# Second attention of a two-layer block: GpSimd instead of VectorE scales the second mixing's weights by the inverse row sums

## The chip, the cores and the metric

The kernel runs on one core of one Trainium2 chip. The metric is the time of one execution on the device in microseconds (us), the median of several. A change of about 1%, 30 us, is what a measurement of this kernel can tell from none.

## The reference

Two layers over a tensor of 2 x 1024 x 128 (batches, tokens, channels), each an attention times a gated feed-forward part, added to the input. The change is in the attention of the second layer, with 16 heads of 64, 4 memory keys and a mixing of the heads before and after the softmax:

```python
dots = jnp.einsum('bhid,bhjd->bhij', q, k) * QK_SCALE
dots = jnp.einsum('hg,bgij->bhij', W_pre_th, dots)
dots = jnp.where(causal[None, None], mask_value, dots)
top = jax.lax.top_k(dots, TOPK)[0]          # TOPK = 64
vk = top[..., -1:]
dots = jnp.where(dots < vk, mask_value, dots)
attn = jax.nn.softmax(dots, axis=-1)
attn = jnp.einsum('hg,bgij->bhij', W_post_th, attn)
out = jnp.einsum('bhij,bhjd->bhid', attn, v)
```

## The kernel before

The program is written engine by engine; each engine runs its own list in order, and semaphores (`wait_ge`, `then_inc`) tie them. A loop runs over the two batches. Within a batch the second attention handles *units* of 8 queries by 16 heads, which fill 128 partitions, with the keys along the free axis. Two units (`j` = 0, 1) make a *pair* `p`; there are 64 pairs. Pair `p` sees `wide(p)` = 4 + 16 (p + 1) keys, so 20 keys in the first and 1028 in the last. Over 512 keys a pair is mixed in two pieces per unit (`cuts`).

All engines run `for i in range(-3, PR)`, a pipeline in which one turn holds steps of several pairs:

- TensorE: `scores` (products of queries and keys, `pa`), `blend` (first mixing into `pb`, with `kron_pre`), `back` (second mixing: `pc` <- `ex`, `mix`; it waits for `p_ready`; it turns the keys to the partitions at once), `weigh` (times the values, after each 8 pairs).
- VectorE: `prepare(i+3)` (moves `pb` to `xs`, row maxima, a sample of high values), `count(i+2)` (one count of values above a bound, waits for `moved[0]`), and for pair `i` `mask`, `sift`, `choose`, `keep`. `keep` zeroes the weights that are not kept in `ex`, sums the rows into `sc`, takes their reciprocal `rec` and makes the second mixing's weights `mix` = `kron_post` * `rec`, one of 128x128 for each unit, which TensorE takes as its moving operand.
- ScalarE: `count` 0, 2 and 3 and `count4` (sign counts with a bound, into `signs`, `last`), `exps`, `back` (copies `pc` to `aT`), `stage` (copies `pa` out), `gather`.
- GpSimd: from the counts it moves the bound of the search, in series of small instructions on 128x2: `move0` to `move3`; `start` and `finish` stand between them. Pairs 12 to 63 (`SOUGHT`) are searched; the pairs before are cut with eight rounds of maxima on VectorE (`rounds`), or need no cut.
- SyncE: the scores travel through DRAM (`dots_dram`), from which `dots` is read.

GpSimd's turn of the pipeline and its first move, and ScalarE's turn, in which `count(i + 1, 3, 1)` stands behind the first copy:

```python
for i in range(-3, PR):        # GpSimd
    move3(i + 1)
    move1(i + 2)
    start(i + 3)
    finish(i + 1)
    move2(i + 2)
    move0(i + 3)
...
count(i + 1, 3, 0)             # ScalarE
...
back(i - 1, 0, 0, 1)
count(i + 1, 3, 1)
back(i - 1, 0, 1, 2)
```

In the rows, `bound<-sample,tmp` is the last instruction of `move0`, `off<-signs` of L1408 the first of `move3`, that of L1396 the first of `move2`, `last` of L1420 the first of `finish`; `junk` are sign counts, `below` is `count4`, `xs<-pb` is `prepare` with its first and `xs<-pb,rm` with its second piece, `wk<-xs,bound` is `count` on VectorE, `wk<-below,xs` is `mask`.

Of the kernel before, what the change touches and what calls it, by code (L numbers as in the profile page):

```python
# [23 lines left out]
ALU = mybir.AluOpType  # L24
# [14 lines left out]
def program(nc, A, out, debug=None):  # L39
# [18 lines left out]
    with ExitStack() as top:  # L58
        def sb(name, shape, dt=F32, ctx=top, side="left"):
            return ctx.enter_context(nc.sbuf_tensor(name, shape, dt, side=side))  # L60
# [4 lines left out]
        def sem(name, ctx=top):  # L65
            return ctx.enter_context(nc.semaphore(name))
# [9 lines left out]
        kron_post = sb("kron_post", [P, H, IL])  # L76
# [9 lines left out]
        with ExitStack() as ctx:  # L86
# [46 lines left out]
            turned = sem("turned", ctx)  # L133
# [178 lines left out]
        def at_least(eng, s, value):  # L312

            if not isinstance(value, int) or value > 0:
                eng.wait_ge(s, value)

        def fresh(ctx, *names):

            sems = [sem(n, ctx) for n in names]
            with nc.Block() as reset:  # L320
                @reset.gpsimd
                def _(pool):
                    for s in sems:
                        pool.sem_clear(s)
            return sems

        with nc.Fori(0, B) as batch, ExitStack() as per_batch:
# [5 lines left out]
            with ExitStack() as layer0:  # L333
# [143 lines left out]
                with ExitStack() as ctx:  # L477
# [6 lines left out]
                    rec = sb("rec", [P, 4], ctx=ctx)  # L484
# [655 lines left out]
            def copies_of(s):  # L1140

                whole = [k for k, rows in key_blocks(s) if rows == P]
                part = [[k] for k, rows in key_blocks(s) if rows != P]
                return part[:1] + [whole[i:i + 4] for i in range(0, len(whole), 4)] + part[1:]
# [6 lines left out]
            n_copies = [len(copies_of(s)) for s in range(G)]  # L1151
# [7 lines left out]
            PS = PR // G  # L1159
# [13 lines left out]
            def wide(p):  # L1173

                return MEM + 2 * IL * (p + 1)
# [15 lines left out]
            def sought(p):  # L1191

                return 2 * (p - SOUGHT[0])
# [13 lines left out]
            def copies_to(t):  # L1207

                return sum(n_copies[e // UT] for e in range(t)) + t // UT
# [6 lines left out]
            with ExitStack() as ctx:  # L1216
# [28 lines left out]
                rec = sb("rec1", [P, 2], ctx=ctx)  # L1245
                mix = sb("mix", [P, 2, P], ctx=ctx)
# [2 lines left out]
                pc = ps("pc2", [P, 2, 512], ctx)  # L1249
                (slot0, slot1, q_in0, q_in1, in0, in1, in2, qk_ready, staged, mixed, xs_ready, sampled, start_ready,  # L1250
                 moved0, moved1, moved2, moved3, seen0, seen1, seen2, seen3, seen4, left_ready, pool_step, ex_ready, ex_zero, step,
                 masked, p_ready, turned, at_ready, out_saved, outside_ready, outside_sum) = fresh(
                    ctx, "slot0", "slot1", "q_in0", "q_in1", "dots_in0", "dots_in1", "dots_in2", "qk_ready", "staged",
                    "mixed", "xs_ready", "sampled", "start_ready", "moved0", "moved1", "moved2", "moved3",
                    "seen0", "seen1", "seen2", "seen3",
                    "seen4", "left_ready", "pool_step", "ex_ready", "ex_zero", "dve_chain", "masked", "p_ready",
                    "turned2", "at_ready", "out_saved", "outside_ready", "outside_sum")
                slot_saved = (slot0, slot1)
                q_in = (q_in0, q_in1)
# [3 lines left out]
                with nc.Block() as block:  # L1263
# [61 lines left out]
                    def _(pool):  # L1325
                        n = [0]

                        def link(ins):

                            n[0] += 1  # L1330
                            ins.then_inc(pool_step, 1)
                            pool.wait_ge(pool_step, n[0])
# [24 lines left out]
                        def shift(p, k, by, base):  # L1357

                            q = p % 4
                            link(nc.gpsimd.tensor_tensor(tmp[:, 2], by, slope[:, q], ALU.mult))  # L1360
                            nc.gpsimd.tensor_tensor(bound[:, q], base, tmp[:, 2], ALU.add).then_inc(moved[k], 1)  # L1361
                            pool.wait_ge(moved[k], p - SOUGHT[0] + 1)

                        def move0(p):

                            if p not in SOUGHT:
                                return
                            q, w = p % 4, wide(p)
                            pool.wait_ge(seen0, sought(p) + 2)
                            gap = 2 * TARGET - w  # L1370
                            nc.gpsimd.tensor_scalar(tmp[:, 0], signs[:, q], gap, BEND0 / (4 * BEND1 * GROW),
                                                    ALU.add, ALU.mult)
                            link(nc.gpsimd.tensor_scalar(tmp[:, 1], signs[:, q], gap + 2 * TARGET / BEND0,
                                                         2 * FLOOR0 * TARGET / BEND0, ALU.add, ALU.max))
                            link(nc.gpsimd.tensor_tensor(off[:, q, 0], tmp[:, 0], tmp[:, 1], ALU.mult))
                            shift(p, 0, off[:, q, 0], sample[:, q, :, 7])

                        def move1(p):

                            if p not in SOUGHT:  # L1380
                                return
                            q = p % 4
                            pool.wait_ge(seen1, sought(p) + 2)
                            link(nc.gpsimd.tensor_scalar(tmp[:, 0], signs[:, q], TARGET / BEND1, FLOOR1 * TARGET / BEND1,
                                                         ALU.add, ALU.max))
                            link(nc.gpsimd.tensor_tensor(off[:, q, 1], tmp[:, 0], signs[:, q], ALU.mult))
                            grow(q, 1)
                            shift(p, 1, off[:, q, 1], bound[:, q])
# [12 lines left out]
                        def move3(p):  # L1401

                            if p not in SOUGHT:
                                return
                            q, w = p % 4, wide(p)
                            unit = GROW * GROW * TARGET / BEND1
                            pool.wait_ge(seen3, sought(p) + 2)
                            link(nc.gpsimd.tensor_scalar(off[:, q, 1], signs[:, q], 2 * TARGET - w, 0.5 * unit,  # L1408
                                                         ALU.add, ALU.mult))
                            nc.gpsimd.tensor_scalar(tmp[:, 3], off[:, q, 1], SLACK * unit, -SLACK * unit, ALU.min, ALU.max)  # L1410
                            grow(q, 1)
                            link(nc.gpsimd.tensor_tensor(tmp[:, 3], off[:, q, 1], tmp[:, 3], ALU.subtract))
                            shift(p, 3, tmp[:, 3], bound[:, q])

                        def finish(p):

                            if p not in SOUGHT:
# [5 lines left out]
                            nc.gpsimd.tensor_scalar(left[:, p, :], left[:, p, :], ROUND, None, ALU.subtract  # L1423
                                                    ).then_inc(left_ready, 1)

                        nc.gpsimd.memset(ex[:], 0.0).then_inc(ex_zero, 1)
                        for i in range(-3, PR):
                            move3(i + 1)
                            move1(i + 2)
                            start(i + 3)  # L1430
                            finish(i + 1)
                            move2(i + 2)
                            move0(i + 3)

                    @block.tensor
                    def _(pe):
# [203 lines left out]
                    def _(dve):  # L1640
                        n = [0]

                        def do(ins):
                            n[0] += 1
                            return ins.then_inc(step, 1)

                        def done(back=0):

                            at_least(dve, step, n[0] - back)
# [96 lines left out]
                        def keep(p, limit):  # L1746

                            w = wide(p)
                            for j in range(2):
                                dve.wait_ge(ex_ready, 2 * p + j + 1)  # L1750
                                done(1)
                                do(nc.vector.scalar_tensor_tensor(ex[:, p % 2, j, 0:w], xs[:, p % 4, j, 0:w], limit[j],  # L1752
                                                                  ex[:, p % 2, j, 0:w], ALU.is_ge, ALU.mult,
                                                                  accum_out=sc[:, j:j + 1]))
                            done()
                            do(nc.vector.reciprocal(rec[:], sc[:]))
                            done()
                            for j in range(2):
                                t = 2 * p + j
                                if p > 0:  # L1760
                                    dve.wait_ge(turned, copies_to(t - 2) + n_copies[(p - 1) // PS])
                                nc.vector.tensor_scalar(mix[:, j, :], kron_post[:].rearrange("p h i -> p (h i)"),  # L1762
                                                        rec[:, j:j + 1], None, ALU.mult).then_inc(p_ready, 1)

                        for i in range(-3, PR):
                            prepare(i + 3, 0, 1)
# [55 lines left out]
            with ExitStack() as ctx:  # L1822
# [9 lines left out]
                mix = sb("again_mix", [P, 2, P], ctx=ctx)  # L1832
# [390 lines left out]
```

## Time and profile before

| | |
|---|---|
| median of 3 runs | 3021.35 us (3017.48 to 3045.21) |
| profiled execution | 3034.58 us, its span 3032.9 us |
| busy: TensorE, VectorE, ScalarE, GpSimd | 73%, 67%, 56%, 30% of the span |
| granted TensorE clock, mean | 0.813 |

The span runs from the first instruction to the last of one profiled execution; its own time is that of the same execution. An engine's busy share counts its instructions, not its waits. "PE" is TensorE, "PEld" its loading of weights, "DVE" VectorE, "ACT" ScalarE, "POOL" GpSimd. A row in order of time gives the start and the length in us, the engine, the line, what is written and read, and in brackets how long the engine had been idle and what ended that.

### The profile page before, as it was taken

To read this page: it belongs to the slowest core of one execution; us is meant where nothing else is said; L and a number is where in the kernel's file an instruction comes from. 1 tells how busy PE (TensorE), PEld (TensorE's weight loads), DVE (VectorE), ACT (ScalarE), POOL (GpSimd) and SP (SyncE) were. 2 spreads that over 40 slices of the span, in tenths; PEclk is the share of its full clock that TensorE was granted. 3 is DMA by queue.
4 is the path that set the end of the run, shared out by engine and by line. 5 is a ranking of instruction groups with operands and counts; after the bars stand their busy time and mean duration, and the time that the engine had idled before them with its cause. 6 is when DMAs were issued, how large, how long until landed. Compare 5 with 4: busy or idle time off the path is not lost. (4 is left out here: it accounts for less than half of the span.)

```text
span 3032.9 us, 55107 instructions
## 1 busy us (share of the span) xinstructions
PE 2215.7 (73%) x15932; PEld 1169.4 (39%) x15932; DVE 2021.6 (67%) x7931; ACT 1687.0 (56%) x3681; POOL 896.9 (30%) x3431
## 2 busy tenths in 40 slices
PE   2699969766777776776576996795677677677765
PEld 1233331243444444444342333322344444444453
DVE  4367624379888987879325774243978888888881
ACT  2167722226777877877222775212367877777751
POOL 2000000005666654545020000000166665544430
PEclk7789968856788888887687998696567888888878
DMA  2300010122333333431222001111223334434302
GB/s 73 91 1 1 0 53 5 71 64 80 90 94 110 113 112 102 119 103 41 85 75 63 1 0 30 28 56 42 67 80 87 110 107 114 117 107 115 93 5 102
DMA packets 182202, 212.91 MB, mean 70 GB/s; under 512 B 75497, under 2 KB 155513, under 8 KB 181113
## 3 DMA queue, kind: packets, MB, share of 16 engines
q1 hardware_dynamic: 181912, 209.56, 24.6%
q8 instruction: 120, 1.97, 0.3%
q14 instruction: 170, 1.38, 0.1%
HBM read 112.40 MB, written 96.99 MB: 69 GB/s over the span
## 5 line engine op out<-in xcount | busy, mean ns | idle before, releaser
L1486 PE MATMUL pc<-mix,ex 128*128 128x128 f32 (+2 forms) x2560 | 509.1, 342 | 441.8 <-ACT aT L1597 225.3
L1486 PEld LDWEIGHTS pc<-mix,ex 128*128 128x128 f32 (+2 forms) x2560 | 376.9, 218 | 681.9 <-DVE mix L1762 249.6
L1466 PE MATMUL pb<-dots,kron_pre 128*128 128x116 f32 (+40 forms) x784 | 380.4, 606 | 57.3 <-DMA dots<-dots_dram 56.5
L614 ACT ACTIVATE pt<-st 128x512 f32<-128x512 f32 x512 | 296.7, 602 | 174.9 <-PE st L542 168.6
L636 DVE TENSOR_REDUCE mx<-sm 128x1 f32<-128x1024 f32 x256 | 306.9, 1219 | 121.8 <-PE sm L527 111.6
L1560 ACT ACTIVATE junk<-xs,bound 128x212 bf16<-128x212 f32 (+44 forms) x416 | 336.7, 809 | 26.3 <-POOL bound L1361 25.7
L1597 ACT COPY aT<-pc 68x128 f32<-68x128 f32 (+4 forms) x704 | 233.0, 337 | 148.0 <-PE pc L1486 145.7
L1722 DVE MAX8 seg<-wk 128x8 f32<-128x26 f32 (+61 forms) x1664 | 243.3, 222 | 0.0
L1572 ACT ACTIVATE below<-xs,bound 128x212 bf16<-128x212 f32 (+25 forms) x208 | 168.4, 810 | 123.0 <-POOL bound L1361 96.1
L1542 ACT COPY dstage<-pa 128x72 f32<-128x72 f32 (+24 forms) x200 | 144.5, 725 | 162.7 <-PE pa L1447 160.6
L1685 DVE TENSOR_SCALAR_CACHE_REDUCE wk<-xs,bound 128x212 f32<-128x212 f32 (+25 forms) x208 | 170.2, 856 | 94.6 <-POOL bound L1361 94.2
L1500 PE MATMUL pc<-aT,vn 128*64 128x64 f32 (+2 forms) x5120 | 213.0, 240 | 8.2 <-ACT aT L1597 8.1
L1466 PEld LDWEIGHTS pb<-dots,kron_pre 128*128 128x128 f32 x784 | 160.0, 248 | 148.5 <-DMA dots<-dots_dram 86.4
L1447 PE MATMUL pa<-kT,qg 64*32 64x258 f32 (+32 forms) x3200 | 192.8, 550 | 31.2 <-DMA qg<-qT_dram 31.2
L542 PE MATMUL st<-qsp,ksp 74*128 (+1 forms) x512 | 199.2, 400 | 16.3 <-ACT pt L614 10.1
L527 PE MATMUL sm<-ksp,qsp 72*128 (+1 forms) x512 | 169.4, 416 | 50.9 <-DVEq L630 45.4
L1500 PEld LDWEIGHTS pc<-aT,vn 128*64 128x64 f32 (+2 forms) x5120 | 188.3, 148 | 43.6 <-ACT aT L1597 14.2
L1585 ACT ACTIVATE ex<-xs,nmax 128x20 f32<-128x20 f32 (+51 forms) x256 | 171.7, 718 | 11.1 <-POOL nmax L1341 11.1
L1560 ACT ACTIVATE junk<-xs,sample 128x212 bf16<-128x212 f32 (+25 forms) x208 | 169.5, 815 | 4.7
L1752 DVE SCALAR_TENSOR_TENSOR ex<-xs,kept,ex 128x212 f32<-128x212 f32 (+25 forms) x208 | 171.6, 861 | 0.0
L1664 DVE TENSOR_SCALAR_CACHE_REDUCE xs<-pb 128x20 f32<-128x20 f32 (+51 forms) x256 | 118.4, 488 | 77.1 <-PE pb L1469 71.1
L1713 DVE SCALAR_TENSOR_TENSOR wk<-below,xs 128x212 f32<-128x212 bf16 (+25 forms) x208 | 156.7, 794 | 0.3 <-issue 0.3
(284 smaller groups left out, 3635.2 us busy)
## 6 DMA issues: line engine op xcount, KB each, us to landing
qT_dram<-qT SPq DMA_DIRECT2D x2, 4096.0 KB
qg<-qT_dram SPq DMA_DIRECT2D x64, 128.0 KB, 6.0
at_dram<-ostage SPq DMA_DIRECT2D x32, 256.0 KB, 6.5
mixed_out<-at_dram SPq DMA_DIRECT2D x16, 512.0 KB, 10.0
qsp<-qk_parts SPq DMA_DIRECT2D x6, 768.0 KB
ksp<-qk_parts SPq DMA_DIRECT2D x6, 768.0 KB
dots_dram<-dstage SPq DMA_DIRECT2D x16, 249.0 KB
dots_dram<-dstage SPq DMA_DIRECT2D x16, 241.0 KB
```

The costliest lines, as they stand in the source:

```text
L542: nc.tensor.matmul(st[:, kt % 2, :], ksp[:, bass.ds(h, 1), kt * P:(kt + 1) * P], qsp[:, bass.ds(h, 1), qc * 512:(qc + 1) * 512], start=Tru ...
L614: nc.scalar.activation(pt[:, kt, :], st[:, kt % 2, :], ACT.Exp).then_inc(st_free, 1)
L636: ins = nc.vector.reduce_max(mx[:, side, qt:qt + 1], sm[:, qt % 2, :], AX_X)
L1447: mm = nc.tensor.matmul(pa[32 * cg:32 * cg + 32, n % 2, a, 0:c1 - c0], qg[a * DH1:(a + 1) * DH1, g % 2, r, :], kT[a * DH1:(a + 1) * DH1, r ...
L1466: mm = nc.tensor.matmul(pb[:, n % 2, 0:c1 - c0], kron_pre[:].rearrange("p h i -> p (h i)"), dots[:, t % 3, c0:c1], start=True, stop=not end)
L1486: mm = nc.tensor.matmul(pc[0:rows, b, m * P:(m + 1) * P], ex[:, p % 2, j, first_of[kb]:first_of[kb] + rows], mix[:, j, :], start=True, sto ...
L1500: mm = nc.tensor.matmul(pc[half * DH1:(half + 1) * DH1, at % 2, r * DH1:(r + 1) * DH1], vn[0:rows, k, h * DH1:(h + 1) * DH1], aT[0:rows, k ...
L1560: nc.scalar.activation(junk[:, 0:w], xs[:, p % 4, j, 0:w], ACT.Sign, scale=-1.0, bias=sample[:, q, j, 7:8] if k == 0 else bound[:, q, j:j ...
L1585: nc.scalar.activation(ex[:, p % 2, j, 0:w], xs[:, p % 4, j, 0:w], ACT.Exp, bias=nmax[:, p % 4, j:j + 1]).then_inc(ex_ready, 1)
L1597: nc.scalar.copy(aT[0:rows, ks[0]:ks[-1] + 1, t % UT, :], pc[0:rows, b, 0:len(ks) * P].rearrange("p (k c) -> p k c", c=P)).then_inc(at_rea ...
L1722: do(nc.vector.max(seg[:, j, m, :], wk[:, j, w * m // SEGS:w * (m + 1) // SEGS]))
L1752: do(nc.vector.scalar_tensor_tensor(ex[:, p % 2, j, 0:w], xs[:, p % 4, j, 0:w], limit[j], ex[:, p % 2, j, 0:w], ALU.is_ge, ALU.mult, accum ...
```

## The change

The two multiplications that make `mix` leave VectorE's `keep` and go to a new function `weights` of GpSimd, which its turn of the pipeline calls last, behind `move0(i + 3)`. A new semaphore `rec_ready` tells GpSimd that `rec` is there; `keep` in turn waits, before it overwrites the sums, until the weights of the pair before are made. The wait for TensorE to have read the old weights (`turned`) moves along.

```diff
+                        def weights(p):
+
+                            if p < 0:
+                                return
+                            pool.wait_ge(rec_ready, p + 1)
+                            for j in range(2):
+                                if p > 0:
+                                    pool.wait_ge(turned, copies_to(2 * p + j - 2) + n_copies[(p - 1) // PS])
+                                nc.gpsimd.tensor_scalar(mix[:, j, :], kron_post[:].rearrange("p h i -> p (h i)"),
+                                                        rec[:, j:j + 1], None, ALU.mult).then_inc(p_ready, 1)
+
...
                             move2(i + 2)
                             move0(i + 3)
+                            weights(i)
...
                             w = wide(p)
+                            at_least(dve, p_ready, 2 * p)
                             for j in range(2):
...
                             do(nc.vector.reciprocal(rec[:], sc[:]))
                             done()
-                            for j in range(2):
-                                t = 2 * p + j
-                                if p > 0:
-                                    dve.wait_ge(turned, copies_to(t - 2) + n_copies[(p - 1) // PS])
-                                nc.vector.tensor_scalar(mix[:, j, :], kron_post[:].rearrange("p h i -> p (h i)"),
-                                                        rec[:, j:j + 1], None, ALU.mult).then_inc(p_ready, 1)
+                            dve.sem_inc(rec_ready, 1)
```

On VectorE, at the end of pair 37 (612 keys) and the start of the next turn, before:

```order
L1752 SCALAR_TENSOR_TENSOR ex,sc<-xs,kept,ex 128x612 [waits dve_chain,ex_ready] x2
L1756 RECIPROCAL rec<-sc 128x2 [waits dve_chain]
L1762 TENSOR_SCALAR mix<-kron_post,rec 128x128 [waits turned2,dve_chain]
L1762 TENSOR_SCALAR mix<-kron_post,rec 128x128 [waits turned2]
L1664 TENSOR_SCALAR xs,rm<-pb 128x338 [waits mixed,dve_chain]
L1664 TENSOR_SCALAR xs,rm<-pb 128x338 [waits mixed]
```

and the same place in the changed kernel:

```order
L1765 SCALAR_TENSOR_TENSOR ex,sc<-xs,kept,ex 128x612 [waits dve_chain,ex_ready,p_ready]
L1765 SCALAR_TENSOR_TENSOR ex,sc<-xs,kept,ex 128x612 [waits dve_chain,ex_ready]
L1769 RECIPROCAL rec<-sc 128x2 [waits dve_chain]
L1676 TENSOR_SCALAR xs,rm<-pb 128x338 [waits dve_chain,mixed]
L1676 TENSOR_SCALAR xs,rm<-pb 128x338 [waits mixed]
```

Between the reciprocal and the next pair's `prepare` nothing is left, and the first instruction of `keep` waits for `p_ready` as well.

On GpSimd, at the end of a turn (`move0`, then the next turn's `move3`), before:

```order
L1371 TENSOR_SCALAR tmp<-signs 128x2 [waits seen0,moved2]
L1373 TENSOR_SCALAR tmp<-signs 128x2
L1375 TENSOR_TENSOR off<-tmp 128x2 [waits pool_step]
L1360 TENSOR_TENSOR tmp<-off,slope 128x2 [waits pool_step]
L1361 TENSOR_TENSOR bound<-sample,tmp 128x2 [waits pool_step]
L1408 TENSOR_SCALAR off<-signs 128x2 [waits seen3,moved0]
```

and in the changed kernel:

```order
L1375 TENSOR_TENSOR off<-tmp 128x2 [waits pool_step]
L1360 TENSOR_TENSOR tmp<-off,slope 128x2 [waits pool_step]
L1361 TENSOR_TENSOR bound<-sample,tmp 128x2 [waits pool_step]
L1434 TENSOR_SCALAR mix<-kron_post,rec 128x128 [waits turned2,rec_ready,moved0]
L1434 TENSOR_SCALAR mix<-kron_post,rec 128x128 [waits turned2]
L1408 TENSOR_SCALAR off<-signs 128x2 [waits seen3]
```

The two multiplications now stand between `move0`, which waits for ScalarE's count 0 of the pair three later (`seen0`), and `move3`.

## Rows read from the trace of the kernel before

**Rows 1.** The page: busy us of each engine (share of span) x instructions.

```profile
PE 2215.7 (73%) x15932; PEld 1169.4 (39%) x15932; DVE 2021.6 (67%) x7931; ACT 1687.0 (56%) x3681; POOL 896.9 (30%) x3431
```

**Rows 2.** Waits, 714 to 878 us: who waited for whom, total us, times, longest.

```profile
POOL off L1408 <- ACT junk L1560: 20.7, 13, 7.9
DVE wk L1685 <- POOL bound L1361: 19.8, 15, 4.7
```

**Rows 3.** In order of time, GpSimd, 793 to 805 us.

```profile
796.02 0.19 POOL L1361 TENSOR_TENSOR bound<-sample,tmp 128x2 f32<-128x2 f32 x1
796.45 0.19 POOL L1408 TENSOR_SCALAR off<-signs 128x2 f32<-128x2 f32 x1 [0.23 <-ACT junk L1560]
...
802.92 0.39 POOL L1396 TENSOR_SCALAR off<-signs 128x2 f32<-128x2 f32 x1
```

**Rows 4.** In order of time, ScalarE, the same stretch.

```profile
795.46 0.24 ACT L1597 COPY aT<-pc 68x128 f32<-68x128 f32 x1
795.61 0.59 ACT L1560 ACTIVATE junk<-xs,bound 128x356 bf16<-128x356 f32 x1
...
796.88 0.91 ACT L1542 COPY dstage<-pa 128x904 f32<-128x904 f32 x1 [0.33 <-PE pa L1447]
798.86 0.59 ACT L1572 ACTIVATE below<-xs,bound 128x356 bf16<-128x356 f32 x1 [1.07 <-POOL bound L1361]
```

**Rows 5.** In order of time, VectorE and TensorE, the same stretch.

```profile
793.59 0.48 DVE L1762 TENSOR_SCALAR mix<-kron_post,rec 128x128 f32<-128x128 f32 x2
...
796.25 0.60 DVE L1685 TENSOR_SCALAR_CACHE_REDUCE wk<-xs,bound 128x372 f32<-128x372 f32 x1 [0.78 <-POOL bound L1361]
...
793.93 1.15 PE L1486 MATMUL pc<-mix,ex 128*68 128x128 f32 x6 [3.97 <-DVE mix L1762]
...
804.82 0.43 PE L1486 MATMUL pc<-mix,ex 128*68 128x128 f32 x2
```

**Rows 6.** In order of time, VectorE, TensorE and GpSimd, 1029 to 1038 us.

```profile
1032.22 0.48 DVE L1762 TENSOR_SCALAR mix<-kron_post,rec 128x128 f32<-128x128 f32 x2
1032.62 0.51 DVE L1664 TENSOR_SCALAR_CACHE_REDUCE xs<-pb 128x346 f32<-128x346 f32 x1
...
1035.49 0.58 DVE L1664 TENSOR_SCALAR_CACHE_REDUCE xs<-pb,rm 128x346 f32<-128x346 f32 x1 [0.24 <-PE pb L1469]
...
1036.86 0.58 DVE L1664 TENSOR_SCALAR_CACHE_REDUCE xs<-pb,rm 128x346 f32<-128x346 f32 x1 [0.78 <-PE pb L1469]
...
1032.56 1.72 PE L1486 MATMUL pc<-mix,ex 128*68 128x128 f32 x10 [3.44 <-DVE mix L1762]
...
1033.23 0.19 POOL L1361 TENSOR_TENSOR bound<-sample,tmp 128x2 f32<-128x2 f32 x1
```

**Rows 7.** Waits, 960 to 1136 us; then one row of ScalarE in order of time.

```profile
PEld pc L1486 <- DVE mix L1762: 40.5, 9, 5.6
...
1147.69 0.94 ACT L1572 ACTIVATE below<-xs,bound 128x772 bf16<-128x772 f32 x1 [2.13 <-POOL bound L1361]
```

**Rows 8.** Instructions on the tile `mix`: ns min/median/max, first and last start.

```profile
L1762 DVE TENSOR_SCALAR mix<-kron_post,rec x256: 273/286/311, 618.4 to 2947.3; 128x128 f32<-128x128 f32 x128
```

**Rows 9.** Groups of GpSimd, xcount | busy us, mean ns; then in order of time.

```profile
L400 POOL COPY q_w_by_channel<-q_w 128x128 f32<-128x128 f32 x8 | 2.4, 405 | 0.1
...
L167 POOL TENSOR_SCALAR_AFFINE_SELECT ident<-ident 128x128 f32<-128x128 f32 x1 | 0.3, 292 | 0.2 <-POOL ident L165 0.2
...
1031.31 0.72 POOL L1361 TENSOR_TENSOR bound<-bound,tmp 128x2 f32<-128x2 f32 x1
```

**Rows 10.** In order of time, the end of a batch, all engines.

```profile
1444.99 0.19 POOL L1420 TENSOR_SCALAR last<-last 128x2 f32<-128x2 f32 x1 [3.10 <-ACT below L1572]
...
1447.98 0.29 DVE L1762 TENSOR_SCALAR mix<-kron_post,rec 128x128 f32<-128x128 f32 x1 [5.62 <-PE pc L1486]
1448.42 2.37 DVE L1713 SCALAR_TENSOR_TENSOR wk<-below,xs 128x1028 f32<-128x1028 bf16 x2 [0.15 <-issue]
...
1459.28 6.90 PE L1486 MATMUL pc<-mix,ex 128*68 128x128 f32 x36 [4.74 <-DVE mix L1762]
```

More of the change, by code:

```diff
@@ L1251, in program @@
                  moved0, moved1, moved2, moved3, seen0, seen1, seen2, seen3, seen4, left_ready, pool_step, ex_ready, ex_zero, step,
-                 masked, p_ready, turned, at_ready, out_saved, outside_ready, outside_sum) = fresh(
+                 masked, rec_ready, p_ready, turned, at_ready, out_saved, outside_ready, outside_sum) = fresh(
                     ctx, "slot0", "slot1", "q_in0", "q_in1", "dots_in0", "dots_in1", "dots_in2", "qk_ready", "staged",
@@ L1255, in program @@
                     "seen0", "seen1", "seen2", "seen3",
-                    "seen4", "left_ready", "pool_step", "ex_ready", "ex_zero", "dve_chain", "masked", "p_ready",
+                    "seen4", "left_ready", "pool_step", "ex_ready", "ex_zero", "dve_chain", "masked", "rec_ready", "p_ready",
                     "turned2", "at_ready", "out_saved", "outside_ready", "outside_sum")
```

## Prediction

> **What bounds the kernel now.** I read the busy shares first, then the waits of the stretches in which the second attention runs (618 to 1478 us, and 2104 to 2960 us in the second batch), then single pairs in order of time on all four engines. VectorE is busy 67% of the span, GpSimd 30% [rows 1], which invites moving work from the one to the other. But shares are averages. What matters is what each engine waits for inside one pair.
>
> Of a batch's 64 pairs, 0 to 11 have no search and are cut by VectorE's eight rounds of maxima. From pair 12 on every pair needs six short series on GpSimd. **Narrow pairs (12 to 27, up to some 450 keys).** Take the pair whose weights are made at 793.59. GpSimd goes from one 0.2 us instruction to the next: `move0` ends at 796.21, and 0.24 us later `move3` begins; that is its only idle time in the pair [rows 3]. VectorE waits 0.78 us for that `move0` [rows 5], 15 times in this stretch [rows 2]. So here the ring goes through GpSimd, not VectorE. What starts `move3` is ScalarE's second sign count, and ScalarE may only make it after it has copied the first block out of PSUM (`back`, then `count`) [rows 4], which needs TensorE's mixing, which needs `p_ready`. **Wide pairs (from about 33).** VectorE makes the weights at 1032.22, TensorE starts at 1032.56 and works without a pause through `back` and `blend`, and VectorE waits 0.24 and 0.78 us for the two results of that blend [rows 6]. Nine times in this stretch TensorE was waiting for the weights, 4.5 us each (40.5 by 9) [rows 7]. Here the ring is weights, TensorE, `prepare`. In both kinds the moment of `p_ready` is on the ring; the 0.4 us that VectorE spends on it is not what costs.
>
> **What is removed.** Two instructions per pair on VectorE, 256 of 286 ns [rows 8]. They overlap: the first starts at 1032.22 and the next work at 1032.62, so 0.40 us of VectorE time per pair [rows 6].
>
> **What is added, and when it runs.** The same two multiplications on GpSimd, behind `move0(i+3)`, and `move0(i+3)` waits for ScalarE's count of a later pair. The weights come at the later of the inverse sums and the end of that move, plus one GpSimd multiplication. The trace has no such instruction on 128x128. Nearest below is the affine select at 292 ns, nearest above the copy of 128x128 f32 at 405 ns [rows 9]. I take 0.40, the copy, as it also reads and writes the full tile; the ends are 0.29 and 0.41 if nothing holds it up. Between GpSimd's instructions pass 0.08 us, and TensorE starts 0.06 us after the weights.
>
> What could hold it up: GpSimd's multiply at 1031.31 took 0.72 us instead of 0.20 while VectorE ran the masking of `keep`, with two operands in SBUF [rows 9]. Directly behind `move0`, VectorE reads PSUM (`prepare`) or makes its count, and GpSimd's 796.45 instruction ran beside such a count in 0.19 us [rows 3, 5]. So I take no hold-up in the sum, and keep 0.5 us per weight as an outer bound. The Trainium skill, "SBUF — State Buffer", section "SBUF: two separate sides", has it that VectorE and GpSimd share a port pair under an exclusive lock, taken by a VectorE instruction with two SBUF inputs or in a two-port mode, and that the loser blocks for the whole instruction; the 0.72 us agrees. The skill's "GPSIMD Engine Reference", section "4.1 Engine selection", calls one-input work on GpSimd roughly line-rate; by that the multiplication would be near 0.3 us and the sum some 6 us lower, as an estimate from that page; no row here shows it.
>
> **Narrow pairs, by the clock.** `move0` ends at 796.21; +0.08 +0.40 gives weights at 796.69 (before: 793.88); +0.06 for TensorE; its two matmuls of the first group take 0.43, as part of the 1.15 for six [rows 5]: 797.18. ScalarE's copy, with 0.07 to see it, starts at 797.25 where it started at 795.46; its sign count comes 0.15 behind, and `move3` 0.84 after that [rows 3, 4]: 798.24 against 796.45, so **+1.8 us**. The second weight (to 797.17) fits in that gap. Nothing in the ring takes the delay back, since GpSimd then has its whole series to do. Next late would be `stage` (796.88), to about 799.7, whose result is wanted by no one before `count4`, itself 1.8 us later (800.7). Pairs 16 and 24 pay nothing: TensorE is in the values' product of a finished block then and starts 8 and 7 us behind the weights. 14 x 1.8 = 25.2 us.
>
> **Wide pairs.** `move0` ends at 1033.42 [rows 6]; +0.08 +0.40 +0.06 gives 1033.96 for TensorE instead of 1032.56, **+1.4 us**. Both blends and both of VectorE's instructions behind them move by that; the 0.40 us saved only makes it wait longer. The nine pairs counted in [rows 7] in this stretch (33 to 43 without 36 and 40): 12.6; pair 36 some 0.3. Pairs 29 to 31 are of the same kind: 3 x 1.4 = 4.2. Pairs 49, 50, 51 and 59, where the move ends 1.4 to 1.6 us behind the sums: 4 x 1.5 = 6.0. Pairs 57 and 58, where VectorE waits on the move and not on the blend, so only part shows: 2 x 0.9 = 1.8. Pairs 45 to 47 and 53 to 55 are cut by ScalarE, which waits 2.1 us at 1147.69 for `move3` [rows 7]; weights 4 us later than now still reach it in time for its copy, so 6 x 0.3 = 1.8. Pairs 32, 40, 44, 48, 52, 56 and 60 have TensorE busy for longer than the delay: nothing. Sum 26.7 us.
>
> **What is gained.** Pairs 3 to 11: VectorE never waits there, GpSimd is free, so 9 x 0.40 = 3.6 us. At the end of a batch VectorE sits 5.62 us before the second weight of pair 62 until TensorE is done with pair 61, with the next mask behind it [rows 10]; GpSimd now takes that wait. The mask is then held by ScalarE's `count4`, which GpSimd's `finish` saw at 1444.99, so it starts near 1445.0 instead of 1448.42; less 0.2 for the slower weights, 3.2 us, all of it on TensorE's 4.7 us wait for the last weights.
>
> **Sum.** 25.2 + 26.7 - 3.6 - 3.2 = 45.1 us per batch, 90 for two. The profiled execution took 3034.58 us (span 3032.9), so 3124.8 by its own time; it lies 13.2 us above the median of 3021.35, so **3111 us**, 3.0% slower. With the multiplication at 0.29 some 31 pairs per batch are 0.11 shorter, 7 us; with half the narrow cost, 25 us less; with hold-ups of 0.5 us, 31 more.
>
> **Rivals.**
> 1. *VectorE decides.* If its chain were what ends each pair and TensorE's later start were covered, every pair would give 0.40: 128 x 0.40 = 51 us, 2970 us, faster. For it: VectorE is the busiest engine in the wide pairs, and pair 30 hardly has a gap. Against: its idle time in front of `prepare` and `count`. It decides only where the weights' delay is below VectorE's slack; that is so in 9 of 64 pairs. 5%.
> 2. *It comes out even.* The narrow ring absorbs the delay (the 1.07 us that ScalarE waits there for `move3` is cover only if `move3` itself did not move), the wide pairs pay half: 2 x (13 - 7) = 12 us, 3033 us. 8%.
> 3. *Only the wide pairs pay:* 2 x (26.7 - 6.8) = 40 us, 3061 us. 8%.
> 4. *GpSimd's multiplication is held up or slow*, 0.9 us instead of 0.40, because its shifted place meets VectorE's two-input instructions: 62 pairs x 0.5 = 31 us more, 3142 us; where the second weight then also runs into `move3`, 3160. 15%.
>
> The forecast has the other 64%. No change in what is launched or read otherwise; the change cannot be without effect, since the instructions stand in GpSimd's program.
>
> **Range and chances.** From rival 3 to the upper end of rival 4: 3060 to 3160 us. The median can be told from no change beyond about 1%, 30 us. Slower by over 1% are the forecast and rivals 3 and 4: 0.87. Within 1%: 0.08. Faster by over 1%: 0.05.
>
> **What the profile of the changed kernel would show.** The weights on GpSimd at 0.3 to 0.45 us, starting 0.08 us behind `move0` in pairs 12 to 60. TensorE's idle time in front of the mixing put down to GpSimd, some 1.4 us longer in each wide pair. VectorE's wait for the blend in wide pairs at 2.4 us instead of 1.0, and GpSimd idle 2 us in front of `move3` in narrow ones. The first narrow pairs 11.7 us apart instead of 9.9, the wide ones 15.2 instead of 13.8. Pairs 3 to 11 0.4 us closer. I am wrong if the copy at 795.46 is not what `move3` waits for, or if pairs 45 to 55 stretch by more than their slack.

## The result: 3.0% slower, and where the profile after shows it

The changed kernel takes 3120.01 us in the median of 4 runs (3116.32 to 3125.19), against 3033.28 us for 4 runs of the kernel before; the ratio is 1.0302, 95% interval 1.0263 to 1.0341. The medians lie 86.7 us apart. The forecast was 3111 us and a ratio of 1.030, 90 us over. The profiled execution spans 3116.6 us, 83.7 more than the one before.

The first view is the tile `mix` in the changed kernel: who makes it, how long one takes (ns, min/median/max), and who waited for it.

```profile
L1434 POOL TENSOR_SCALAR mix<-kron_post,rec x256: 604/611/3318, 620.2 to 3029.1; 128x128 f32<-128x128 f32 x128
...
  PEld pc L1498: 489.5, 102
  PE pc L1498: 439.9, 102
...
  DVE ex L1765: 0.5, 2
```

One multiplication takes 611 ns on GpSimd, where VectorE took 286 [rows 8] and I had put 400. TensorE waits for it in 102 of 128 pairs, where it was 85. The last row is the new wait of VectorE's `keep` for `p_ready`: it held VectorE twice, 0.5 us in all, so it is not what costs.

**A narrow pair** (the one whose weights answer to [rows 3 to 5]), in order of time; first GpSimd, then ScalarE, then TensorE.

```profile
808.55 0.19 POOL L1361 TENSOR_TENSOR bound<-sample,tmp 128x2 f32<-128x2 f32 x1
808.84 1.21 POOL L1434 TENSOR_SCALAR mix<-kron_post,rec 128x128 f32<-128x128 f32 x2
811.18 0.19 POOL L1408 TENSOR_SCALAR off<-signs 128x2 f32<-128x2 f32 x1 [1.12 <-ACT junk L1572]
...
810.25 0.26 ACT L1609 COPY aT<-pc 68x128 f32<-68x128 f32 x1 [1.69 <-PE pc L1498]
810.41 0.59 ACT L1572 ACTIVATE junk<-xs,bound 128x356 bf16<-128x356 f32 x1
...
812.86 0.91 ACT L1554 COPY dstage<-pa 128x904 f32<-128x904 f32 x1 [1.39 <-PE pa L1459]
813.67 0.59 ACT L1584 ACTIVATE below<-xs,bound 128x356 bf16<-128x356 f32 x1
...
809.51 1.55 PE L1498 MATMUL pc<-mix,ex 128*68 128x128 f32 x6 [5.94 <-POOL mix L1434]
```

`move0` ends at 808.74, the weights start 0.10 behind it, TensorE starts at 809.51, the copy 0.74 behind that, `move3` at 811.18. That is 2.44 us from the end of `move0` to `move3`, where it was 0.24 [rows 3]. ScalarE waits 1.69 us for the copy; in the pair before, it did not wait there [rows 4].

**A wide pair**, VectorE, GpSimd and TensorE in order of time; it answers to [rows 6].

```profile
1048.90 0.51 DVE L1676 TENSOR_SCALAR_CACHE_REDUCE xs<-pb 128x338 f32<-128x338 f32 x1 [0.24 <-DVE rec L1769]
...
1049.71 0.19 POOL L1361 TENSOR_TENSOR bound<-sample,tmp 128x2 f32<-128x2 f32 x1
...
1050.00 1.21 POOL L1434 TENSOR_SCALAR mix<-kron_post,rec 128x128 f32<-128x128 f32 x2
1050.67 2.40 PE L1498 MATMUL pc<-mix,ex 128*68 128x128 f32 x10 [5.08 <-POOL mix L1434]
...
1054.25 0.57 DVE L1676 TENSOR_SCALAR_CACHE_REDUCE xs<-pb,rm 128x338 f32<-128x338 f32 x1 [2.59 <-PE pb L1481]
...
1055.09 0.57 DVE L1676 TENSOR_SCALAR_CACHE_REDUCE xs<-pb,rm 128x338 f32<-128x338 f32 x1 [0.26 <-PE pb L1481]
```

TensorE starts 2.01 us behind the end of the reciprocal (1048.66), where it was 0.37, and VectorE waits 2.85 us for the blend (2.59 + 0.26) instead of 1.02. Two smaller things stand in these rows. The ten matmuls take 2.40 us where they took 1.72 [rows 6]. And VectorE is idle 0.24 us between the reciprocal and `prepare`; before, 0.04 us lay between the reciprocal and the weights.

**Stretches.** The time between the ends of `rec` of the named pairs, in us, first and second batch:

| pairs | before | after | forecast of the change |
|---|---|---|---|
| 3 to 12 | 83.9, 83.9 | 82.6, 82.6 | -3.6 |
| 12 to 28 | 177.3, 180.7 | 199.8, 197.4 | +25.2 |
| 28 to 61 | 533.1, 531.2 | 560.2, 558.8 | +26.7 |
| 61 to 63, and to TensorE's start of 63 | 30.2, 30.2 | 27.7, 27.7 | -3.2 |

That is +45.8 and +40.5 us, 86 us in all, where the prediction had 90. How far such a figure can be trusted is seen where nothing was changed: in the kernels below that leave a stretch as it was, pairs 12 to 28 took 174.5 to 178.3 us and pairs 28 to 61 took 530.0 to 532.1. So the 180.7 before in the second batch is a long one, and the narrow pairs cost more than 20 us in both batches.

**The end of a batch**, GpSimd, VectorE and TensorE, answering to [rows 10].

```profile
1492.78 2.37 DVE L1725 SCALAR_TENSOR_TENSOR wk<-below,xs 128x1028 f32<-128x1028 bf16 x2 [3.10 <-ACT below L1584]
...
1495.52 1.20 POOL L1434 TENSOR_SCALAR mix<-kron_post,rec 128x128 f32<-128x128 f32 x2
...
1503.44 3.97 POOL L1434 TENSOR_SCALAR mix<-kron_post,rec 128x128 f32<-128x128 f32 x2 [6.73 <-DVEq L1771]
...
1506.81 3.39 PEld L1498 LDWEIGHTS pc<-mix,ex 128*68 128x68 f32 x16 [5.03 <-POOL mix L1434]
```

VectorE's mask of pair 63 no longer waits behind the weights of 62 (they come at 1495.52, the mask starts at 1492.78), and pairs 61 to 63 are 5.6 us shorter. But the last pair's two weights take 3.97 us together, the first of them the 3318 ns of the first view: VectorE has begun its next instruction, `tensor_tensor` over 128x2496 with two operands in SBUF, which took 2.75 us in both kernels, and GpSimd is held up behind it. Of the gain, 3.1 us go back.

### The profile page after: what moved, and what is told of

Same layout as the page of the kernel before. It is cut to its first block and busy times, and to the rows that moved or that the text cites. A ratio compares the mean times of both kernels' runs of the same rounds, so it can differ in the third digit from the quotient of the medians.

```text
span 3116.6 us, 55115 instructions
## 1 busy us (share of the span) xinstructions
PE 2197.1 (70%) x15932; PEld 1172.4 (38%) x15932; DVE 1975.4 (63%) x7675; ACT 1702.2 (55%) x3681; POOL 1071.4 (34%) x3687
## 5 line engine op out<-in xcount | busy, mean ns | idle before, releaser
L1498 PE MATMUL pc<-mix,ex 128*128 128x128 f32 (+2 forms) x2560 | 524.2, 353 | 567.8 <-POOL mix L1434 439.9
L1498 PEld LDWEIGHTS pc<-mix,ex 128*128 128x128 f32 (+2 forms) x2560 | 392.2, 226 | 805.6 <-POOL mix L1434 489.5
L1478 PE MATMUL pb<-dots,kron_pre 128*128 128x116 f32 (+40 forms) x784 | 366.7, 593 | 23.5 <-DMA dots<-dots_dram 23.1
L1512 PE MATMUL pc<-aT,vn 128*64 128x64 f32 (+2 forms) x5120 | 202.7, 233 | 13.9 <-ACT aT L1609 13.8
L1676 DVE TENSOR_SCALAR_CACHE_REDUCE xs<-pb,rm 128x343 f32<-128x343 f32 (+32 forms) x136 | 83.3, 613 | 190.4 <-PE pb L1481 185.5
L1434 POOL TENSOR_SCALAR mix<-kron_post,rec 128x128 f32<-128x128 f32 x256 | 160.0, 634 | 117.3 <-DVEq L1771 97.3
L1512 PEld LDWEIGHTS pc<-aT,vn 128*64 128x64 f32 (+2 forms) x5120 | 179.6, 142 | 47.1 <-ACT aT L1609 23.7
```

Of the source, the lines that this page charges most:

```text
L1478: mm = nc.tensor.matmul(pb[:, n % 2, 0:c1 - c0], kron_pre[:].rearrange("p h i -> p (h i)"), dots[:, t % 3, c0:c1], start=True, stop=not end)
L1498: mm = nc.tensor.matmul(pc[0:rows, b, m * P:(m + 1) * P], ex[:, p % 2, j, first_of[kb]:first_of[kb] + rows], mix[:, j, :], start=True, sto ...
L1512: mm = nc.tensor.matmul(pc[half * DH1:(half + 1) * DH1, at % 2, r * DH1:(r + 1) * DH1], vn[0:rows, k, h * DH1:(h + 1) * DH1], aT[0:rows, k ...
L1676: nc.vector.tensor_scalar(xs[:, p % 4, j, c0:c1], pb[:, at % 2, 0:c1 - c0], 0.0, rm[:, q, m - 1, j:j + 1] if m > 0 else None, ALU.add, ALU ...
```

## The experiments

The kernel before was measured again beside each of these, at 3026 us in the median. "Over before" is the ratio times that; the medians themselves lie up to 3 us from it. The stretches are those of one profiled execution each.

**Lateness without moved work.** VectorE makes the weights as before; TensorE waits for `move0`'s end as well.

```diff
                             if first == 0:
                                 pe.wait_ge(p_ready, t + 1)
+                                if j == 0 and p + 3 in SOUGHT:
+                                    pe.wait_ge(moved0, p + 3 - SOUGHT[0] + 1)
```

> VectorE makes both weights as before, GpSimd does nothing new; TensorE's second mixing of a pair waits in addition for the end of move0 of the pair three later, so the mixing is late without any work being moved. My theory (the moment of the second mixing is on the ring): TensorE starts 0.06 us behind move0 instead of some 0.75 us behind it, so narrow pairs cost 1.8 - 0.5 = 1.3 us and wide ones 1.6 - 0.7 = 0.9 us: about 34 us per batch, 65 us in all over the kernel before, 3098. Rival (GpSimd's added work is the cost, the place of the weights is not): no change from before.

Measured: 3079.98 us, a ratio of 1.0187 (1.0152 to 1.0222), 57 us over before, where 65 were expected. The lateness alone costs, on engines that have not one instruction more. Pairs 12 to 28 took 191.8 and 192.0 us (+14.5 and +11.3), 28 to 61 took 549.4 and 544.7 (+16.3 and +13.5). In order of time, TensorE and ScalarE in a narrow pair of it:

```profile
808.47 0.19 POOL L1361 TENSOR_TENSOR bound<-sample,tmp 128x2 f32<-128x2 f32 x1
808.73 0.69 PEld L1488 LDWEIGHTS pc<-mix,ex 128*68 128x68 f32 x6 [1.33 <-issue]
...
809.20 0.26 ACT L1599 COPY aT<-pc 68x128 f32<-68x128 f32 x1 [0.56 <-PE pc L1488]
...
810.22 0.57 POOL L1408 TENSOR_SCALAR off<-signs 128x2 f32<-128x2 f32 x1 [1.56 <-ACT junk L1562]
```

The copy waits 0.56 us where the changed kernel's waits 1.69. Of the 1.13 us between them 0.70 are TensorE's start, which there comes 0.77 us behind `move0` and here 0.07, as no multiplication stands between; 0.27 are the time from that start to the copy; the rest is that ScalarE was free a little earlier there.

**Work without lateness.** VectorE makes the weights; GpSimd makes two multiplications for nobody behind `move0`.

```diff
                             move0(i + 3)
+                            if i >= 0:
+                                for j in range(2):
+                                    link(nc.gpsimd.tensor_scalar(spare[:], kron_post[:].rearrange("p h i -> p (h i)"),
+                                                                 ranks1[:, j:j + 1], None, ALU.mult))
```

> VectorE makes both weights as before; GpSimd makes two multiplications of 128x128 of the same kind into a spare tile behind each move0, for nobody. My theory: wide pairs lose nothing, as GpSimd waits some 2 us behind move0 there; narrow ones lose what 1.4 us of work exceeds the idle 0.24 us, about 1.2 us in 14 pairs of a batch: 33 us in all over before, 3065. If only the lateness of the weights counts: no change. Rival (GpSimd's added work is the whole cost): 80 us or more over before.

Measured: 3049.40 us, 1.0067 (1.0036 to 1.0099), 20 us over, where 33 were expected. Pairs 12 to 28 took 191.9 and 191.0 us (+14.6 and +10.3), pairs 28 to 61 took 531.7 and 531.2 (-1.4 and 0.0). GpSimd in order of time, one narrow pair and one wide one:

```profile
806.09 1.32 POOL L1437 TENSOR_SCALAR spare<-kron_post,ranks 128x128 f32<-128x128 f32 x2
807.50 0.55 POOL L1409 TENSOR_SCALAR off<-signs 128x2 f32<-128x2 f32 x1
```

```profile
1035.24 1.32 POOL L1437 TENSOR_SCALAR spare<-kron_post,ranks 128x128 f32<-128x128 f32 x2
1037.04 0.19 POOL L1409 TENSOR_SCALAR off<-signs 128x2 f32<-128x2 f32 x1 [0.48 <-ACT junk L1565]
```

In the narrow pair GpSimd goes on without a pause, so its work is on the ring; in the wide one it still waits 0.48 us behind both. In narrow pairs work and lateness each cost about the same (+14.6 and +10.3; +14.5 and +11.3), and the changed kernel pays +22.5 and +16.7, less than their sum. A reason could be that they lie beside each other in time, as the second weight runs while TensorE and ScalarE are at the first; no run shows that.

**Each multiplication twice,** the first into a spare tile.

```diff
                             for j in range(2):
...
+                                link(nc.gpsimd.tensor_scalar(spare[:], kron_post[:].rearrange("p h i -> p (h i)"),
+                                                             rec[:, j:j + 1], None, ALU.mult))
                                 nc.gpsimd.tensor_scalar(mix[:, j, :], kron_post[:].rearrange("p h i -> p (h i)"),
                                                         rec[:, j:j + 1], None, ALU.mult).then_inc(p_ready, 1)
```

> The changed kernel with each weight multiplied twice on GpSimd, first into a spare tile, so the first weight comes later by 0.62 us and about 0.15 between. My theory (the first weight's delay is paid once per pair where the mixing waits for it): 62 to 70 pairs x 0.75 = 47 to 53 us above the changed kernel, about 3170. Rival (GpSimd's work counts, so both extra multiplications do, in every pair from 12 to 60): 98 x 1.5 = 147 us above it.

Measured: 3202.16 us, 1.0582 (1.0523 to 1.0642) against the kernel before, so 82 us above the changed one by the medians (90 by what each is over the kernel before measured beside it): between the two expectations. Pairs 12 to 28 are 11.6 and 16.4 us longer than in the changed kernel, 28 to 61 30.9 and 34.1, some 1.0 us a pair. The theory was off in its count and in its price. It had 31 to 35 pairs of a batch at 0.75 us; 37 pairs in the first batch and 41 in the second are over 0.3 us longer than in the changed kernel, by 1.25 us each on average, though TensorE starts only 0.70 us later in a wide pair. Pairs 46 and 47, which paid nothing in the changed kernel (17.3 and 17.5 us, before 17.3 and 17.4), take 20.5 and 20.8 us here, 3 us more each. So the price of lateness is not linear. That these pairs had slack which the first delay used up would explain that they pay at all, not that they pay 3 us for it; this stays open.

**The weights ahead of `move0`.**

```diff
+                            weights(i)
                             move0(i + 3)
-                            weights(i)
```

> The changed kernel with the weights made ahead of move0(i+3) instead of behind it. My theory: the weights are then only 0.5 us later than VectorE's in wide pairs, but move0 comes 1.4 us later and VectorE's count waits for it: 1.2 us per pair; narrow pairs 1.2 us, since GpSimd's ring is longer by its own work: about 75 us over before, 10 to 15 below the changed kernel. Rival (the place behind move0 is the whole cost): within 10 us of the kernel before.

Measured: 3067.18 us, 1.0136 (1.0095 to 1.0178), 41 us over. So over half of the loss goes with one line moved, where I had expected 75 us over, but the rival is not right either. Pairs 28 to 61 are only 7.3 and 1.2 us longer than before, pairs 12 to 28 13.7 and 7.4, and pairs 3 to 12 3.7 and 3.6. In order of time, a wide pair:

```profile
1036.20 1.22 POOL L1434 TENSOR_SCALAR mix<-kron_post,rec 128x128 f32<-128x128 f32 x2 [0.38 <-POOL bound L1361]
1036.87 2.10 PEld L1498 LDWEIGHTS pc<-mix,ex 128*68 128x68 f32 x10 [4.48 <-POOL mix L1434]
...
1038.64 0.19 POOL L1361 TENSOR_TENSOR bound<-sample,tmp 128x2 f32<-128x2 f32 x1
1038.86 0.90 DVE L1697 TENSOR_SCALAR_CACHE_REDUCE wk<-xs,bound 128x660 f32<-128x660 f32 x1 [1.70 <-POOL bound L1361]
...
1041.79 0.57 DVE L1676 TENSOR_SCALAR_CACHE_REDUCE xs<-pb,rm 128x338 f32<-128x338 f32 x1 [0.71 <-PE pb L1481]
```

TensorE starts 0.90 us behind the reciprocal instead of 2.01. VectorE now waits 1.70 us for `move0` and 0.71 us for the blend: a wait in place of a wait, but 2.41 us in all instead of the changed kernel's 2.85.

**Narrow pairs alone, wide pairs alone.** GpSimd makes the weights where `on_gpsimd` says so (12 to 27; 28 to 60), VectorE the others.

```diff
+            def on_gpsimd(p, j):
+
+                return 12 <= p < 28
```

> GpSimd makes the weights of pairs 12 to 27 alone, VectorE all others. My theory: the stretch from pair 12 to pair 28 is 17 to 22 us per batch longer, the rest of the batch as before: 40 us over the kernel before. Rival (the narrow pairs have slack, the loss sits in the wide ones): under 10 us over it.

> GpSimd makes the weights of pairs 28 to 60 alone, VectorE all others. My theory: the stretch from pair 28 to 61 is 27 us per batch longer, as in the changed kernel, the rest as before: 50 to 55 us over the kernel before; with the narrow ones alone (26 us per batch measured over the kernel before at most) that makes up the whole loss. Rival (the loss of the wide pairs is handed on from late narrow ones): under 20 us over it.

Measured: narrow alone 3074.55 us, 1.0164 (1.0107 to 1.0221); wide alone 3093.61 us, 1.0216 (1.0181 to 1.0251); that is 50 and 65 us over, where 40 and 50 to 55 were expected. In the profiles pairs 12 to 28 are 18.5 and 19.4 us longer with the narrow ones alone, and pairs 28 to 61 32.6 and 34.3 us longer with the wide ones alone, more than the 27 of the whole change. The profile of the narrow ones alone is that of the fastest of five executions, 3054.27 us, 20 under their median. Both kinds pay for themselves, but their sum, 115 us over, is more than the whole change costs. Some 2 us of a batch lie at the border: in the changed kernel pair 27 is 3.6 us longer and pair 28 then 2.3 shorter in the first batch, and with the wide ones alone neither moves by over 0.2. The rest I have not taken apart.

**The second unit's weights alone on GpSimd.**

```diff
+                return j == 1
```

> VectorE makes the first unit's weights of each pair, GpSimd only the second unit's, behind move0. My theory: the first mixing is on time again, so wide pairs cost nothing; narrow pairs pay one multiplication less GpSimd's idle 0.24 us, 0.45 us in 14 pairs of a batch; VectorE saves nothing that counts: 3 to 15 us over the kernel before. Rival (both weights are needed early): 40 us or more over it.

Measured: 3026.61 us, 1.0002 (0.9970 to 1.0034): no difference, where 3 to 15 us were expected. But this is a balance. In its profile pairs 12 to 28 are 8.6 and 2.6 us longer than before, so the second weight's work still costs the narrow pairs 0.4 to 1.0 us each (pairs 13 to 16 and 18 to 23), near the 0.45 that I had put. Pairs 28 to 61 are 8.2 us longer in the first batch, all of it in pair 40, and 3.9 shorter in the second. Pairs 61 to 63 are 4.5 and 6.9 us shorter, since it is the second weight of pair 62 that VectorE waits for [rows 10]. The rival, that both weights are needed early, is out; the large part of the loss hangs on the first unit's weight.

**Pairs 61 and 62 alone.**

```diff
+                return p in (61, 62)
```

> GpSimd makes the weights of pairs 61 and 62 alone, behind which no move0 stands, VectorE all others. My theory: VectorE no longer sits 2.1 and 5.6 us in front of these weights, the last two pairs are 5.6 us shorter per batch as in the changed kernel, and pair 63 has its weights at once: 11 us below the kernel before, a ratio of 0.9964. Rival (the gain comes back at the end, as TensorE has to finish pair 62 anyway): no difference.

Measured: 3010.78 us, 0.9951 (0.9917 to 0.9986), the median of 12 executions against 23 of the kernel before. That is 0.5% under it, and the interval does not reach 1, but it is less than the 1% that I call a change. It is over 3% under the changed kernel. In order of time, VectorE and then GpSimd at the end of a batch:

```profile
1426.25 2.34 DVE L1732 SCALAR_TENSOR_TENSOR wk<-below,xs 128x1012 f32<-128x1012 bf16 x2 [0.22 <-DVE rec L1776]
...
1439.76 2.37 DVE L1732 SCALAR_TENSOR_TENSOR wk<-below,xs 128x1028 f32<-128x1028 bf16 x2 [3.10 <-ACT below L1591]
1450.31 0.48 DVE L1786 TENSOR_SCALAR mix<-kron_post,rec 128x128 f32<-128x128 f32 x2
```

```profile
1429.89 1.22 POOL L1441 TENSOR_SCALAR mix<-kron_post,rec 128x128 f32<-128x128 f32 x2
1442.50 1.19 POOL L1441 TENSOR_SCALAR mix<-kron_post,rec 128x128 f32<-128x128 f32 x2
```

The masks of 62 and 63 no longer stand behind weights that wait for TensorE, and pair 63's weights, on VectorE and ahead of its long instruction, take 0.48 us. Pairs 61 to 63 took 24.2 us in both batches, before 29.8. Twice 5.6 us is what was expected, but the 29.8 is not fixed: in three other kernels in which VectorE makes these weights (GpSimd's work alone, narrow alone, wide alone) the same pairs took 26.5 to 29.8, with VectorE's wait in front of the second weight of pair 62 at 4.3 to 5.6 us. So the gain lies between 2.3 and 5.6 us per batch.

**The price of the multiplication.** Before the first turn, GpSimd with nothing beside it:

```diff
+                        for at, size in ((0, 32), (32, 64), (96, 128), (224, 128)):
+                            nc.gpsimd.tensor_scalar(spare[:, at:at + size], ..., ranks1[:, 1:2], None, ALU.mult)
+                        nc.gpsimd.tensor_scalar(spare[:, 352:480], ..., 2.0, None, ALU.mult)
+                        nc.gpsimd.tensor_copy(spare[:, 480:608], ...)
```

> The changed kernel with seven instructions more on GpSimd before the second attention's first turn of each batch, into a spare tile: the multiplication by a column at 32, 64, 128 and 128 elements in each partition, then 128 by a constant, then a plain copy of 128. It measures the price that my prediction took as 0.40 us and the traces since show as 0.61. If the price lies in the elements (my view): about 0.2 us plus 3.2 ns for each element, 0.30, 0.41 and 0.61 us, with the constant the same, and the copy near 0.40. Rival (a fixed price of the column operand): 0.5 us or more at 32 elements, and 0.40 or less with the constant. The time as a whole stays that of the changed kernel.

One execution, 3122.84 us, as the changed kernel. The groups of GpSimd at this place, busy us and mean ns:

```profile
L1440 POOL TENSOR_SCALAR spare<-kron_post,ranks 128x128 f32<-128x128 f32 x2 | 1.2, 616 | 0.0
L1442 POOL TENSOR_SCALAR spare<-kron_post 128x128 f32<-128x128 f32 x1 | 0.5, 540 | 0.0
L1440 POOL TENSOR_SCALAR spare<-kron_post,ranks 128x64 f32<-128x64 f32 x1 | 0.5, 454 | 0.0
L1440 POOL TENSOR_SCALAR spare<-kron_post,ranks 128x32 f32<-128x32 f32 x1 | 0.4, 391 | 0.0
L1444 POOL COPY spare<-kron_post 128x128 f32<-128x128 f32 x1 | 0.3, 302 | 0.0
```

From 32 to 64 elements 63 ns, from 64 to 128 162 ns: 2.0 to 2.5 ns for each element, on some 0.33 us that come anyway. The column operand adds 76 ns over a constant. My 0.2 us and 3.2 ns for each element is out (391 and 454 ns at 32 and 64, where I had 0.30 and 0.41 us), and so is the rival with 0.5 us at 32 elements. These are one or two instructions of each kind in a batch. A plain copy of the same tile takes half, 302 ns, so a copy's price is not a multiplication's; the copy of [rows 9] at 405 ns was one with a rearranged view.

## Why the prediction was right, step by step, and what it mis-sized

- **The bound.** Right: the moment of `p_ready` is on the ring in both kinds of pairs. Shown by the lateness alone (+57 us with no work moved) and by the second unit alone (no difference in all). What the working left out is that in narrow pairs GpSimd's two multiplications cost by themselves too: +14.6 and +10.3 us with the weights on time. It had counted the second one as fitting in a gap.
- **What is removed.** Mis-sized: VectorE's saving of 0.40 us per pair is 0.15 to 0.19 in pairs 3 to 7 and 9 to 11 and none in pair 8 (1.3 us in the nine, not 3.6). Between `rec` and `prepare` VectorE now stands idle for 0.24 us; what is there is the wait for the reciprocal, the increment of `rec_ready` and the waits of `prepare`. The trace of the second unit alone tells some of it: there VectorE makes a weight right behind the increment, and stands idle for 0.15 us in 127 of 128 pairs, where it is 0.04 without the increment. So 0.11 us are the increment's, and the 0.04 hold the wait for the reciprocal.
- **The multiplication.** Mis-sized: 0.40 was 0.61 us, outside the ends of 0.29 and 0.41 and inside the outer bound of 0.5 us more. The Trainium skill's "GPSIMD Engine Reference", section "4.1 Engine selection", has one-input work on GpSimd at roughly line-rate. The copy at 302 ns agrees with the 0.3 us that I estimated from it, the multiplication at 611 doesn't, and the measurement decides.
- **Narrow pairs.** The working for one pair stands: `move3` comes 2.44 us behind `move0` (0.24 + 1.8 = 2.0 forecast), the 0.4 more being the multiplication and the slower TensorE. The sum came to +22.5 and +16.7 instead of +25.2, and the shortfall lies in two pairs, 17 and 25, which follow on those in which TensorE is at the values' product. They took 16.6 and 16.4 us before in the first batch and 16.0 and 20.1 in the second, and changed by +0.1 and -2.0, and by -2.1 and -5.8. The other fourteen sum up to +24.4 and +24.5. With the wide ones alone, where no narrow pair is changed, the same two are 1.5 and 2.0 us shorter, and 1.5 and 4.1; so their giving back is not shown to be an effect of the change.
- **Wide pairs.** +27.1 and +27.6 against +26.7. That the total fits so well is luck. Pairs 32, 40, 44, 48, 52, 56 and 60, put at nothing, gave back 8.1 and 7.6 us; all the others together paid 35.2 us in both batches, where they were priced at 26.7. The nine of pairs 33 to 43 paid 1.7 us each on average, not 1.4. Pairs 45 and 53, put at 0.3, paid 2.7 and 3.9, which is the second sign of being wrong that the prediction named: they stretched by more than the slack it gave them.
- **The end of the batch.** The freed wait gave 5.6 us against this profile before, more than the 3.4 that I counted, and 3.1 were lost again to the held-up weights of pair 63. That VectorE's two-input instruction can hold GpSimd up stood in [rows 9], but I had not looked for it at this place.
- **What the profile would show.** `prepare`'s wait at 2.4 us was 2.85; narrow pairs 11.7 apart were 11.4 to 12.3 (pairs 13 to 23, without 17); wide ones 15.2 were 14.4 to 17.2; TensorE 1.4 us later was 1.6.
- **The rivals.** VectorE as what decides (2970 us) and the even case are out by the result, and rival 3 by the narrow ones alone (+50 us). Rival 4's slow multiplication came true in part, 0.2 of its 0.5 us, and not by a hold-up but by its own price, save in pair 63.

## What to carry to other kernels

Before moving work off a busy engine, find out what ends each turn of the pipeline: here it was the moment at which a small result became ready, and that moment is set by the longest queue in front of it, not by the engine's busy share. An instruction put behind a wait inherits that wait; a single line moved ahead of `move0` took back over half of the loss, and leaving only the first unit's weight where it was took back all, with the help of a gain at the end of each batch. And a busy engine can gain from a move in the few places where its instruction waits for somebody else with useful work queued behind it, as in pairs 61 and 62.

## What the runs showed of the hardware that I had not expected

After the longer wait TensorE ran at a lower clock. Three windows each of the wide pair, before and then after: idle, the group of mixings behind it, the rest. A row gives the window and its length, then the busy us of PE, PEld, DVE, ACT and POOL, then the granted clock, and last the busy share and the GB/s of the DMA engines.

```profile
1029.10:1032.50 3.40, 0.02 (x1) 0.00 (x0) 3.33 (x19) 3.37 (x9) 2.55 (x8) 1.00 0.26 75
1032.56:1034.28 1.72, 1.72 (x11) 1.72 (x12) 1.72 (x6) 1.72 (x5) 0.62 (x4) 0.73 0.81 243
1034.30:1036.80 2.50, 2.50 (x14) 1.02 (x17) 1.54 (x6) 1.39 (x4) 1.09 (x6) 0.51 0.27 87
```

```profile
1045.60:1050.60 5.00, 0.00 (x0) 0.00 (x0) 4.63 (x22) 4.97 (x12) 3.84 (x12) 0.70 0.30 77
1050.67:1053.07 2.40, 2.40 (x11) 2.40 (x12) 0.99 (x4) 1.09 (x3) 0.95 (x4) 0.50 0.74 184
1053.07:1055.00 1.93, 1.93 (x11) 0.91 (x9) 0.58 (x2) 0.59 (x1) 1.38 (x7) 0.66 0.31 62
```

The two pairs are neighbours (37 after, 38 before, 338 and 346 elements in a blend). Before, the clock was granted in full over the 3.4 us of idle time and the group of mixings still got 0.73; after, it was 0.70 on the mean over 5.00 us of idle time, so it fell within them, and the group ran at 0.50, the lower of the two levels (1.2 GHz), from its start and took 2.40 us instead of 1.72. From the start of that group to the end of the third window it is 4.33 us after and 4.24 before, since the clock was low in the blend before, too (0.51).

The length of the wait alone does not tell the clock. In the kernel before, pair 34's group also ran at 0.50, behind a wait of 3.50 us, where pair 38's had 3.44:

```profile
977.42 2.40 PE L1486 MATMUL pc<-mix,ex 128*68 128x128 f32 x10 [3.50 <-DVE mix L1762]
```

It goes with what the wide pairs paid. In pairs 29 to 60 of a batch, without every fourth from 32 on, the first ten mixings were at 0.50 in 7 pairs before and in 17 after, of 24, in both batches. Of the nine pairs of 33 to 43, the four that were at 0.50 in both kernels (33, 34, 35, 41) paid 1.2 us each on average, the other five 2.1. The prediction had no term for the clock, and this is the likely source of the 1.7 us instead of 1.4; no run sets the clock apart from the wait. Over the whole span the mean clock was no lower (0.822 against 0.813, and 0.809 to 0.829 among runs of the kernel before).
